# Router gates of a mixture-of-experts block: one scratch row in DRAM for each expert, or sixteen copies of it

## The chip, the cores and the metric

The kernel runs on the 8 cores of one Trainium2 chip. Each core takes 16 of the 128 batch elements, 1024 tokens of width 128, and all cores hold the same weights; they exchange nothing. The metric is the device time in microseconds of the slowest core.

## What is computed

A gated block: cross-attention and a feed-forward part, each added to the residual. The reference, cut to what matters:

```python
x = x + tanh(g_xattn[0]) * xattn(layernorm(x), ctx, ctx, mask, wq, bq, wk, bk, wv, bv)
x = x + tanh(g_ffn[0])   * ffn(layernorm(x), gate_w, expert_bias, w1, w2, w3, sw1, sw2, sw3)

def ffn(x, ...):                                  # E = 16 experts, TOP_K = 4, width 128
    router_logits = x @ gate_w.T
    _, sel = top_k(router_logits + expert_bias, TOP_K)
    rw = softmax(take_along_axis(router_logits, sel, -1))
    g = zeros((T, E)).at[arange(T)[:, None], sel].add(rw)
    for e in range(E):                            # every expert for every token, times its gate
        routed = routed + g[:, e:e + 1] * swiglu(x, w1[e], w2[e], w3[e])
    return swiglu(x, sw1, sw2, sw3) + routed
```

## The kernel before

Everything is held in SBUF in fp32, split in a high and a low part where a matmul needs both. One hand-written list of steps, `schedule()`, sets the order of the instructions on all five engines; each engine walks the list and emits its own part of a step. Attention comes first, in quarters of 256 tokens. The feed-forward part runs in two chunks of 512 tokens. A chunk has 17 `ffn` steps, 16 experts and the shared expert, and tokens lie along the free dimension there, hidden units on the 128 partitions.

One `ffn` step of an expert goes through the engines in this way. TensorE forms both up projections (six matmuls, L457 to L459), ScalarE applies silu (L699), VectorE multiplies the two (`probs_h`, L940), GpSimd multiplies by the expert's gate (`probs`, L1020), ScalarE and VectorE split the product into `u_h` (L616) and `u_l` (L810), and TensorE adds the down projection (three matmuls, L438 to L441). The down projection of a step stands three steps behind the up projections. The hidden buffers have two slots and `u_h`, `u_l` three, so a late gate holds up VectorE and TensorE within about three steps.

The gate of expert e is one number for each token, and it is wanted on all 128 partitions, since tokens are along the free dimension. So the gates go through DRAM (step `gateT`). TensorE transposes them, ScalarE puts them into `gateTr`, 16 partitions (one for each expert) of 512 tokens in the storage of `xnT`. SP writes them to `gate_scr` (L396), waits until they have landed, and reads them back into `gate_b` [128 partitions, 16 experts, 512 tokens] (L408), with every row read by all 128 partitions. The read is cut into five DMAs by `GATE_GROUPS`:

```python
GATE_GROUPS = ((0, 1), (1, 3), (3, 7), (7, 11), (11, EXPERTS))
```

So the groups have 1, 2, 4, 4 and 5 experts, 256 KB of SBUF for each expert and 4 MB for a chunk. GpSimd waits for a group ahead of the group's first expert only. In chunk 0 the step `gateT` stands in the last quarter of attention, ahead of the first expert, and the groups from the third on also wait until the weights' staging area, which shares `gate_b`'s memory, is free. In chunk 1 it stands ahead of `ffn` step 15 of chunk 0, and each group waits until chunk 0 has used its experts.

Of the kernel before, what the change touches and what calls it, by code (L numbers as in the profile page):

```python
# [12 lines left out]
F32 = mybir.dt.float32  # L13
# [10 lines left out]
EXPERTS, TOP_K = 16, 4  # L24
BATCH = BATCH_ALL // CORES
TOKENS = BATCH * SEQ
# [5 lines left out]
CHUNKS = ((0, 2), (2, 4))  # L32
# [5 lines left out]
VCOLS = 2 * DH + 1  # L38
STEPS = EXPERTS + 1
RING = 4  # L40

GATE_GROUPS = ((0, 1), (1, 3), (3, 7), (7, 11), (11, EXPERTS))
WARM = 7
# [78 lines left out]
def after(eng, sem, count):  # L122

    if count > 0:
        eng.wait_ge(sem, count)


def build(nc, x, ctxT, mask, pack_a, pack_b, w1T, w2T, w3T, out):
    with ExitStack() as ctx:
        def sb(name, shape, dt=F32):  # L130
            return ctx.enter_context(nc.sbuf_tensor(name, shape, dt))

        def sem(name):
            return ctx.enter_context(nc.semaphore(name))

        def sems(name, n):
            return [sem(f"{name}{i}") for i in range(n)]
# [2 lines left out]
        out_t = out.rearrange("b s d -> (b s) d").rearrange("(t p) d -> p t d", p=128)  # L140
        mask_scr = nc.dram_tensor("mask_scr", [2, TOKENS], F16, kind="Internal").ap()
        q_scr, k_scr = (nc.dram_tensor(n, [128, 2, TOKENS], F16, kind="Internal").ap() for n in ("q_scr", "k_scr"))
        gate_scr = nc.dram_tensor("gate_scr", [EXPERTS, TOKENS], F32, kind="Internal").ap()


        pack_a_s, pack_b_s = sb("pack_a_s", list(pack_a.shape)), sb("pack_b_s", list(pack_b.shape))
# [1 line left out]
        for pack, widths in ((pack_a_s, PACK_A), (pack_b_s, PACK_B)):  # L148
            at = 0
            for name, width in widths.items():  # L150
# [33 lines left out]
        maxT_s = sb("maxT_s", [2 * QB * GROUPS * 2, QUARTERS, 128], F16)  # L184
        probs, probs_h, probs_l = (sb(n, [128, RING, 512], dt)
                                   for n, dt in (("probs", F32), ("probs_h", F16), ("probs_l", F16)))
        prob, prob_h, prob_l = ([m[:, i, :] for i in range(RING)] for m in (probs, probs_h, probs_l))
        inv_sum = sb("inv_sum", [128, TILES, PAIRS, 2])
# [10 lines left out]
        gateTr = xnT[0:EXPERTS, :]  # L199


        CH = QT * max(b - a for a, b in CHUNKS)
# [5 lines left out]
        gate_b = sb("gate_b", [128, EXPERTS, CH])  # L208
# [19 lines left out]
        def out_bank(t):  # L228
            return Y[0] if t % 2 else O
# [7 lines left out]
        d_max, d_scr = sems("d_max", QUARTERS), sem("d_scr")  # L237
# [31 lines left out]
        def tile_slice(part):  # L269
            return slice(part[0] * QTILES, part[1] * QTILES)  # L270

        def cols(part):
            return slice(part[0] * QT, part[1] * QT)
# [4 lines left out]
        def late(part):  # L278
            return slice(cols(part).start - width(PROJ[0]), cols(part).stop - width(PROJ[0]))
# [20 lines left out]
        def probs_done(eng, f):  # L300


            if f < 2:
                eng.wait_ge(pv_mm, 2 * TILES - RING + 2 * f + 2)
                eng.wait_ge(p_lo, 2 * TILES - 1 + f)
# [11 lines left out]
        def half_tiles(c, half):  # L317
            a = CHUNKS[c][0] * QTILES + half * QTILES
            return slice(a, a + QTILES)
# [8 lines left out]
        def spread_maxima(eng, q):  # L328

            eng.wait_ge(m_c, q + 1)  # L330
            eng.dma_start(
                q_diag[SROWS:KROWS, diag_slot(q), :, :, :].rearrange("h b g (a j) s -> h (b g a) (j s)", j=2),
                maxT_s[:, q, :]).then_inc(d_max[q], 16)
# [3 lines left out]
        @block.sync  # L337
        def _(sp):
            def load_x(i):
                sp.dma_start(x_s[:, tile_slice(CHUNKS[i]), :], x_t[:, tile_slice(CHUNKS[i]), :]).then_inc(d_x[i], 16)  # L340

            def load_ctx(i):
                sp.dma_start(ctx_s[:, cols(PROJ[i])], ctxT[:, cols(PROJ[i])]).then_inc(d_ctx[i], 16)

            def load_weights(n):
                a, b = PIECES[n]
                for w_in, w, landed in ((w1_in, w1T, d_w1[n]), (w3_in, w3T, d_w3[n])):
                    sp.dma_start(w_in[:, a:b, :], w.rearrange("p (e i) -> p e i", i=128)[:, a:b, :]).then_inc(landed, 16)

            load_x(0)  # L350
            load_ctx(0)
            sp.dma_start(mask_s[:, :], mask).then_inc(d_mask, 16)
            load_ctx(1)
            load_x(1)
            load_weights(0)
            load_weights(1)

            sp.wait_ge(c_mask, 3)
            for r, m in ((0, mask_h), (1, mask_l)):
                sp.dma_start(mask_scr[r].rearrange("(b s) -> b s", s=SEQ), m[:, :]).then_inc(d_mask_scr, 16)  # L360
            sp.wait_ge(d_mask_scr, 32)
            sp.wait_ge(z_stack, 2)
            sp.dma_start(k_stack[TERMS * 32:SROWS, :, :],
                         mask_scr.unsqueeze(1).to_broadcast([2, GROUPS, TOKENS])).then_inc(d_mask_k, 16)
            load_ctx(2)
            load_weights(2)
            load_weights(3)

            for step, n, *more in schedule():
                if step in ("q_rest", "k_rest"):  # L370

                    done, through, both, scr = (
                        (q_lo, d_q_scr, q_hl, q_scr) if step == "q_rest" else (k_lo, d_k_scr, k_hl, k_scr))
                    sp.wait_ge(done, n)
                    sp.dma_start(scr[:, :, cols(PROJ[n])], both[:, :, late(PROJ[n])]).then_inc(through, 16)
                if step in ("q_stack", "k_stack"):

                    through, landed, stack, scr, terms = (
                        (d_q_scr, d_q, q_stack, q_scr, (0, 0, 1)) if step == "q_stack" else
                        (d_k_scr, d_k, k_stack, k_scr, (0, 1, 0)))  # L380
                    at = cols(PROJ[n])
                    sp.wait_ge(through, 16 * n)
                    for r, part in enumerate(terms):
                        sp.dma_start(stack[32 * r:32 * r + 32, :, at],
                                     scr[:, part, at].rearrange("(g p) n -> p g n", p=32)).then_inc(landed, 16)
                if step == "maxT" and n > 1:
                    spread_maxima(sp, n)
                if step == "w2_load":

                    sp.wait_ge(d_max[1], 16)  # L390
                    sp.dma_start(w2_in[:, :, :], w2T.rearrange("p (e i) -> p e i", i=128)).then_inc(d_w2, 16)
                if step == "gateT":

                    at = cols(CHUNKS[n])
                    sp.wait_ge(g_c, n + 1)
                    sp.dma_start(gate_scr[:, at], gateTr[:, at]).then_inc(d_scr, 16)  # L396
                    sp.wait_ge(d_scr, 16 * (n + 1))
                    for experts, landed in zip(GATE_GROUPS, d_gate):
                        group = slice(*experts)
                        if n == 0 and group.stop * CH > EXPERTS * CH - STAGED:  # L400

                            sp.wait_ge(w_lo, 2 * len(PIECES))
                            if group.stop * CH > EXPERTS * CH - STAGED // 3:
                                sp.wait_ge(w2_lo, len(PIECES))
                        if n > 0:

                            sp.wait_ge(f_gated, EXPERTS * (n - 1) + group.stop)
                        sp.dma_start(gate_b[:, group, :], gate_scr[group, at].partition_broadcast(128)).then_inc(landed, 16)  # L408
                if step == "out":
                    for half in range(2):  # L410
                        at = half_tiles(n, half)
                        sp.wait_ge(y_out, 2 * n + half + 1)
                        sp.dma_start(out_t[:, at, :], out_s[:, at, :]).then_inc(d_out, 16)
            sp.wait_ge(d_out, 2 * 16 * len(CHUNKS))

        @block.tensor
        def _(pe):
# [49 lines left out]
            for step, n, *more in schedule():  # L467
# [67 lines left out]
                if step == "pv":  # L535
# [10 lines left out]
                    for r in range(PAIRS // 2):  # L546
                        pair = PAIRS // 2 * half + r
                        dst = bank[out_bank(t)][:, pair * 2 * VCOLS:(pair + 1) * 2 * VCOLS]
                        hi, lo = (m[n % RING][:, r * 128:(r + 1) * 128] for m in (prob_h, prob_l))
                        pe.matmul(dst, hi, v_h[:, t, pair, :], start=True, stop=False)  # L550
# [54 lines left out]
        def _(act):  # L605
# [12 lines left out]
            for step, n, *more in schedule():  # L618
# [46 lines left out]
                if step == "st":  # L665
                    act.wait_ge(st_mm, n + 1)

                    after(act, p_lo, n + 1 - RING)
                    act.activation(prob[n % RING][:, :], bank[H1[n % 2]][:, :], ACT.Exp, scale=SCALE)  # L669
                    after(act, pv_mm, n + 1 - RING)  # L670
# [410 lines left out]
```

## Time and profile before

| | us |
|---|---|
| time, median of 3 runs | 180.41 (180.33 to 181.91) |
| span of the profiled execution, slowest core (7) | 182.6 |
| spans of the 8 cores in it | 166.3 to 182.6 |
| TensorE matmuls busy | 134.8 (74%) |
| VectorE busy | 125.2 (69%) |
| GpSimd busy | 97.2 (53%) |
| ScalarE busy | 84.2 (46%) |
| the line that has most of the chain that ended last | GpSimd's gate multiply, L1020, 10% |

The page gives no device time of the profiled execution beside its span. A span counts from a core's first instruction to its last. The times in the views are counted from the first instruction of the core in question. A row of waits says which engine waited, for whom, how long in all and how often. In a timeline the bracket at the end of a row is the idle time of the engine before the instruction, with what ended it.

### The profile page before, as it was taken

To read this page: it belongs to the slowest core of one execution; us is meant where nothing else is said; L and a number is where in the kernel's file an instruction comes from. 1 tells how busy PE (TensorE), PEld (TensorE's weight loads), DVE (VectorE), ACT (ScalarE), POOL (GpSimd) and SP (SyncE) were. 2 spreads that over 40 slices of the span, in tenths; PEclk is the share of its full clock that TensorE was granted. 3 is DMA by queue.
4 is the path that set the end of the run, shared out by engine and by line. 5 is a ranking of instruction groups with operands and counts; after the bars stand their busy time and mean duration, and the time that the engine had idled before them with its cause. 6 is when DMAs were issued, how large, how long until landed. Compare 5 with 4: busy or idle time off the path is not lost.

```text
span 182.6 us, 2561 instructions; the slowest of 8 cores (166.3 to 182.6 us)
## 1 busy us (share of the span) xinstructions
PE 134.8 (74%) x789; PEld 94.1 (52%) x789; DVE 125.2 (69%) x301; ACT 84.2 (46%) x161; POOL 97.2 (53%) x90
## 2 busy tenths in 40 slices
PE   6176376856496349949578499986997669999982
PEld 1034243335284227646246288754775446888850
DVE  0379998785789975988356566997772518677761
ACT  3043832482447666672363432443632625455531
POOL 4091594094582976719370563556633456576630
PEclk9966855555558555578999958999999996999999
DMA  3970753127330000002899559000079999940002
GB/s 92 270 202 7 200 182 83 59 87 145 111 143 4 0 9 0 0 12 26 116 126 149 138 119 245 3 0 0 7 72 144 147 192 147 183 100 0 0 0 57
DMA packets 11678, 16.33 MB, mean 89 GB/s; under 512 B 1130, under 2 KB 6250, under 8 KB 11538
## 3 DMA queue, kind: packets, MB, share of 16 engines
q1 hardware_dynamic: 11246, 15.40, 41.2%
q10 hardware_dynamic: 420, 0.79, 1.3%
q8 instruction: 6, 0.10, 0.2%
q14 instruction: 6, 0.05, 0.1%
HBM read 14.73 MB, written 1.38 MB: 88 GB/s over the span
## 4 chain that ended last, share of the span: by engine, by line
DVE 36%; PE 20%; issue 16%; POOL 12%; DMA 7%; ACT 6%; POOLq 1%; DVEq 0%; ACTq 0%
POOL probs L1020 10%; DVE u_l L810 5%; DVE probs_h L940 5%; ACT u_h L616 4%; DMA x_s<-in_x 4%; DVE row_max L893 4%; DMA q_diag<-maxT_s 3%; DVE q_diag L874 3%; PE bank L531 2%; PE bank L514 2%; DVE neg_max L899 2%; DVE xn L742 2%; DVE x L912 2%; PE bank L479 2%; PE bank L457 2%
## 5 line engine op out<-in xcount | busy, mean ns | idle before, releaser
L1020 POOL TENSOR_TENSOR probs<-probs_h,gate_b 128x512 f32<-128x512 f32 x32 | 46.0, 1446 | 41.2 <-DVE probs_h L940 23.4
L810 DVE TENSOR_TENSOR u_l<-probs,u_h 128x512 fp32r<-128x512 f32 x34 | 29.3, 865 | 24.1 <-ACT u_h L616 24.1
L616 ACT ACTIVATE u_h<-probs 128x512 fp32r<-128x512 f32 x34 | 21.3, 630 | 43.2 <-POOL probs L1020 42.5
L457 PE MATMUL bank<-x_h,w_h 128*128 128x512 f32 x68 | 29.7, 436 | 0.3
L458 PE MATMUL bank<-x_h,w_l 128*128 128x512 f32 x68 | 28.6, 421 | 0.0
L459 PE MATMUL bank<-x_l,w_h 128*128 128x512 f32 x68 | 28.5, 418 | 0.0
L940 DVE TENSOR_TENSOR probs_h<-probs_l,bank 128x512 f32<-128x512 f32 x32 | 21.8, 681 | 7.2 <-PE bank L459 6.2
L699 ACT ACTIVATE probs_l<-bank 128x512 f32<-128x512 f32 x34 | 19.9, 586 | 6.4 <-PE bank L459 3.7
L438 PE MATMUL bank<-u_h,w_h 128*128 128x512 f32 x34 | 14.7, 433 | 8.7 <-ACT u_h L616 8.7
L1004 POOL TENSOR_TENSOR probs_l<-probs,probs_h 128x512 f16<-128x512 f32 x16 | 18.2, 1160 | 0.4 <-ACT probs_h L671 0.4
L441 PE MATMUL bank<-u_l,w_h 128*128 128x512 f32 x34 | 15.2, 446 | 4.1 <-DVE u_l L810 3.8
L457 PEld LDWEIGHTS bank<-x_h,w_h 128*128 128x128 f32 x68 | 14.0, 205 | 3.2 <-issue 0.7
L458 PEld LDWEIGHTS bank<-x_h,w_l 128*128 128x128 f32 x68 | 14.0, 207 | 3.0
L459 PEld LDWEIGHTS bank<-x_l,w_h 128*128 128x128 f32 x68 | 13.8, 203 | 3.4
L439 PE MATMUL bank<-u_h,w_l 128*128 128x512 f32 x34 | 13.9, 408 | 0.0
L514 PE MATMUL bank<-k_stack,q_diag 98*128 98x64 f16 x128 | 8.7, 236 | 6.9 <-DVE q_diag L874 3.5
L438 PEld LDWEIGHTS bank<-u_h,w_h 128*128 128x128 f32 x34 | 6.7, 196 | 13.6 <-ACT u_h L616 11.1
L669 ACT ACTIVATE probs<-bank 128x512 f32<-128x512 f32 x16 | 9.6, 599 | 6.9 <-PE bank L531 6.8
L531 PE MATMUL bank<-q_diag,k_stack 100*64 100x256 f16 x64 | 8.9, 403 | 4.9 <-DMA q_diag<-maxT_s 4.0
L893 DVE TENSOR_REDUCE row_max<-bank 128x8 f32<-128x512 f32 x16 | 10.4, 686 | 2.9 <-PE bank L514 2.8
L514 PEld LDWEIGHTS bank<-k_stack,q_diag 98*128 98x128 f16 x128 | 7.0, 124 | 9.7 <-issue 5.3
L998 POOL TENSOR_TENSOR w_l<-gate_b,w_h 128x640 fp32r<-128x640 f32 (+2 forms) x8 | 10.9, 1396 | 2.0 <-ACT w_h L647 2.0
(118 smaller groups left out, 242.0 us busy)
## 6 DMA issues: line engine op xcount, KB each, us to landing
gate_b<-gate_scr SPq DMA_DIRECT2D x4, 1024.0 KB, 19.6
gate_b<-gate_scr SPq DMA_DIRECT2D x2, 1280.0 KB, 24.6
gate_b<-in_w2T SPq DMA_DIRECT2D x1, 1088.0 KB, 5.3
gate_b<-gate_scr SPq DMA_DIRECT2D x2, 512.0 KB, 9.8
gate_b<-in_w1T SPq DMA_DIRECT2D x2, 320.0 KB, 7.3
gate_b<-in_w3T SPq DMA_DIRECT2D x2, 320.0 KB, 7.5
x_s<-in_x SPq DMA_DIRECT2D x2, 256.0 KB, 7.0
gate_b<-gate_scr SPq DMA_DIRECT2D x2, 256.0 KB, 6.7
```

The source lines that it names most:

```text
L438: pe.matmul(bank[Y[c]][:, 0:CH], w2_h[:, w, :], u_h[f % 3][:, :], start=(s == 0), stop=False)
L457: pe.matmul(dst[:, :], hi[:, w, :], x2_h[:, at], start=True, stop=False)
L458: pe.matmul(dst[:, :], lo[:, w, :], x2_h[:, at], start=False, stop=False)
L459: pe.matmul(dst[:, :], hi[:, w, :], x2_l[:, at], start=False, stop=True).then_inc(done, 1)
L514: last = pe.matmul(dst[:, at:at + SEQ], q_diag[0:SROWS, n % (2 * QB), g, 2 * jp:2 * jp + 2, :], k_stack[0:SROWS, g, n * SEQ:(n + 1) * SEQ] ...
L616: act.activation(u_h[f % 3][:, :], gated_hid[f % 2][:, :], ACT.Copy).then_inc(f_uh, 1)
L699: act.activation(silu[f % 2][:, :], bank[H1[f % 2]][:, :], ACT.Silu).then_inc(f_silu, 1)
L810: dve.tensor_tensor(u_l[f % 3][:, :], gated_hid[f % 2][:, :], u_h[f % 3][:, :].bitcast(F32), ALU.subtract).then_inc(f_ul, 1)
L893: dve.tensor_reduce(row_max[:, n, :, :], bank[W[n % 2]].rearrange("p (g a n) -> p g a n", g=GROUPS, a=2), AX_X, ALU.max).then_inc(s_max, 1)
L940: dve.tensor_tensor(dst[:, :], silu[f % 2][:, :], bank[H3[f % 2]][:, :], ALU.mult).then_inc(f_hid, 1)
L1004: pool.tensor_tensor(prob_l[n % RING][:, :], prob[n % RING][:, :], prob_h[n % RING][:, :], ALU.subtract).then_inc(p_lo, 1)
L1020: pool.tensor_tensor(gated_hid[f % 2][:, :], hid[f % 2][:, :], gate_b[:, e, :], ALU.mult).then_inc(f_gated, 1)
```

## The change

The scratch becomes `[2 chunks, 16 copies, 16 experts, 512 tokens]`, 1 MB and not 64 KB. The write of a chunk puts each expert's row down 16 times: 512 KB leave the chip's SBUF and not 32 KB. In the read, partitions 0 to 7 read copy 0, partitions 8 to 15 copy 1, and so on. Since a group's experts now lie one behind the other in a copy, a partition's share of a group is one contiguous piece (2 to 10 KB) and not one piece of 2 KB for each expert.

```diff
+COPIES = 16
@@
-        gate_scr = nc.dram_tensor("gate_scr", [EXPERTS, TOKENS], F32, kind="Internal").ap()
+        gate_scr = nc.dram_tensor("gate_scr", [len(CHUNKS), COPIES, EXPERTS, TOKENS // len(CHUNKS)], F32,
+                                  kind="Internal").ap()
@@
                     at = cols(CHUNKS[n])
                     sp.wait_ge(g_c, n + 1)
-                    sp.dma_start(gate_scr[:, at], gateTr[:, at]).then_inc(d_scr, 16)
+                    sp.dma_start(gate_scr[n].rearrange("r e t -> e r t"),
+                                 gateTr[:, at].unsqueeze(1).to_broadcast([EXPERTS, COPIES, CH])).then_inc(d_scr, 16)
                     sp.wait_ge(d_scr, 16 * (n + 1))
@@
-                        sp.dma_start(gate_b[:, group, :], gate_scr[group, at].partition_broadcast(128)).then_inc(landed, 16)
+                        sp.dma_start(gate_b[:, group, :].rearrange("p e t -> p (e t)"),
+                                     gate_scr[n, :, group, :].rearrange("r e t -> r (e t)").unsqueeze(1).to_broadcast(
+                                         [COPIES, 128 // COPIES, (group.stop - group.start) * CH])).then_inc(landed, 16)
```

No instruction is added, taken away or moved on any engine; the number and the order of the DMAs stay too. On SP, around the gates of chunk 0 and of chunk 1, the program before has these rows (the number ahead is the place on the queue, then the line, the tile written and read, and the shape):

```order
28 L396 DMA gate_scr<-xnT 16x512
29 L408 DMA gate_b<-gate_scr 128x512
30 L408 DMA gate_b<-gate_scr 128x2x512
31 L408 DMA gate_b<-gate_scr 128x4x512 x2
32 L408 DMA gate_b<-gate_scr 128x5x512
33 L396 DMA gate_scr<-xnT 16x512
```

The changed program has these at the same places:

```order
28 L398 DMA gate_scr<-xnT 16x16x512
29 L411 DMA gate_b<-gate_scr 128x1x512
30 L411 DMA gate_b<-gate_scr 128x1x1024
31 L411 DMA gate_b<-gate_scr 128x1x2048 x2
32 L411 DMA gate_b<-gate_scr 128x1x2560
33 L398 DMA gate_scr<-xnT 16x16x512
```

Only the shapes differ: 16 times as many rows in the write, and one long row for each partition in the reads.

## Rows read from the trace of the kernel before

**Rows 1.** Spans and granted TensorE clock of five of the eight cores.

```profile
core 1: 180.7 us, clock 0.839
...
core 3: 180.8 us, clock 0.799
core 4: 179.7 us, clock 0.825
core 5: 166.3 us, clock 0.800
...
core 7: 182.6 us, clock 0.804
```

**Rows 2.** GpSimd's timeline on core 7: start, us, instruction, idle time before it.

```profile
89.91 1.26 POOL L1020 TENSOR_TENSOR probs<-probs_h,gate_b 128x512 f32<-128x512 f32 x1 [2.91 <-DMA gate_b<-gate_scr]
...
93.39 1.27 POOL L1020 TENSOR_TENSOR probs<-probs_h,gate_b 128x512 f32<-128x512 f32 x1 [0.78 <-DMA gate_b<-gate_scr]
...
100.75 2.49 POOL L1020 TENSOR_TENSOR probs<-probs_h,gate_b 128x512 f32<-128x512 f32 x2 [4.55 <-DMA gate_b<-gate_scr]
...
137.50 1.28 POOL L1020 TENSOR_TENSOR probs<-probs_h,gate_b 128x512 f32<-128x512 f32 x1 [2.68 <-DMA gate_b<-gate_scr]
141.15 2.52 POOL L1020 TENSOR_TENSOR probs<-probs_h,gate_b 128x512 f32<-128x512 f32 x2 [2.37 <-DMA gate_b<-gate_scr]
148.11 2.50 POOL L1020 TENSOR_TENSOR probs<-probs_h,gate_b 128x512 f32<-128x512 f32 x2 [4.45 <-DMA gate_b<-gate_scr]
```

**Rows 3.** GpSimd's waits on core 5 from 85 us on: total, times, longest.

```profile
POOL probs L1020 <- DMA gate_b<-gate_scr: 2.4, 1, 2.4
```

**Rows 4.** SP's timeline on core 7: start, us, issues of the gate DMAs.

```profile
80.99 0.32 SPq L396 DMA_DIRECT2D gate_scr<-xnT  x1
83.39 10.21 SPq L408 DMA_DIRECT2D gate_b<-gate_scr  x5
128.92 0.33 SPq L396 DMA_DIRECT2D gate_scr<-xnT  x1
130.59 5.61 SPq L408 DMA_DIRECT2D gate_b<-gate_scr  x5
```

**Rows 5.** The same timeline on core 5.

```profile
78.59 0.32 SPq L396 DMA_DIRECT2D gate_scr<-xnT  x1
80.53 8.94 SPq L408 DMA_DIRECT2D gate_b<-gate_scr  x5
119.90 0.33 SPq L396 DMA_DIRECT2D gate_scr<-xnT  x1
121.52 4.67 SPq L408 DMA_DIRECT2D gate_b<-gate_scr  x5
```

**Rows 6.** The same timeline on core 4, chunk 1.

```profile
130.08 5.02 SPq L408 DMA_DIRECT2D gate_b<-gate_scr  x5
```

**Rows 7.** Core 7 by windows: busy us of engines, PEclk, DMA share, GB/s.

```profile
90.00:95.00 5.00, 2.98 (x11) 1.66 (x11) 1.98 (x3) 2.30 (x5) 3.88 (x5) 1.00 1.06 149
...
105.00:110.00 5.00, 5.00 (x17) 4.22 (x16) 3.03 (x10) 1.75 (x3) 2.74 (x2) 0.50 0.70 127
```

**Rows 8.** Core 6 by windows.

```profile
90.00:95.00 5.00, 3.93 (x16) 2.34 (x15) 4.00 (x6) 3.43 (x8) 2.27 (x2) 1.00 1.00 142
```

**Rows 9.** Core 5 by windows, in chunk 1's reads.

```profile
125.00:130.00 5.00, 5.00 (x23) 4.00 (x22) 3.44 (x5) 2.24 (x5) 3.72 (x4) 1.00 1.02 281
135.00:140.00 5.00, 5.00 (x25) 4.15 (x24) 4.44 (x7) 2.81 (x6) 3.35 (x3) 1.00 0.89 112
```

**Rows 10.** Core 6 by windows, in the loading of inputs and weights.

```profile
6.00:9.00 3.00, 1.94 (x8) 1.22 (x8) 1.72 (x12) 1.70 (x4) 1.30 (x3) 1.00 0.91 259
```

**Rows 11.** Core 7 by windows, the same stretch.

```profile
6.00:9.00 3.00, 0.11 (x1) 0.14 (x2) 1.42 (x10) 0.00 (x0) 0.00 (x0) 0.92 1.01 296
```

**Rows 12.** DMA issues on core 7: count, KB each, us to landing.

```profile
q_scr<-q_hl SPq DMA_DIRECT2D x1, 256.0 KB, 2.4
...
gate_scr<-xnT SPq DMA_DIRECT2D x2, 32.0 KB, 2.0
```

**Rows 13.** DMA issues on core 5 in 121.4 to 121.8 us.

```profile
gate_b<-gate_scr SPq DMA_DIRECT2D x1, 256.0 KB, 3.9
```

## The prediction

> **What bounds the kernel now.** I read the spans of the cores first. They lie far apart: core 5 is done after 166.3 us, and cores 1, 3, 4 and 7 need 179.7 to 182.6 [rows 1]. All cores run the same program on as much data, so the slowest core's excess is waiting, and the metric is that core's.
>
> Next, GpSimd on core 7, the slowest. The gate multiply L1020 starts six times only when a gate DMA has landed: after 2.91, 0.78 and 4.55 us of idling in chunk 0 and after 2.68, 2.37 and 4.45 us in chunk 1, 17.7 us in all [rows 2]. These are the first three groups of each chunk, and the last two are never waited for. Core 5 waited once, for 2.4 us [rows 3]. In an `ffn` step everything behind L1020 (u_h, u_l, the down projection) hangs on it, so these waits come through.
>
> How much of a wait reaches the end, the two cores tell together. From the scratch write of chunk 0 to that of chunk 1, core 7 takes 128.92 - 80.99 = 47.9 us [rows 4], core 5 119.90 - 78.59 = 41.3 [rows 5]: 6.6 us more for 8.2 - 2.4 = 5.8 us more of waiting, a factor of 1.1. One reason for more than one: after the long wait core 7's TensorE runs at a granted clock of 0.50, which is 1.2 GHz, from 105 to 110 us [rows 7]. From chunk 1's write to the end it is 182.6 - 128.9 = 53.7 against 166.3 - 119.9 = 46.4: 7.3 us more for 9.5 us of waiting, a factor of 0.77.
>
> Then the rate of the reads. Core 7 gets 149 GB/s from 90 to 95 us [rows 7], core 6 in the same stretch 142 [rows 8]. A core that reads while its neighbour doesn't is twice as fast: core 5 issues its chunk 1 reads at 121.52 [rows 5] and moves 281 GB/s from 125 to 130 us; core 4 issues its own at 130.08 [rows 6], and core 5 falls to 112 [rows 9]. (Each core's clock starts with its own first instruction, so this alignment is good to a microsecond or so.) Is that just what two cores can draw together? No: while inputs and weights are loaded, cores 6 and 7 get 259 and 296 GB/s in the same three microseconds [rows 10, 11], 555 together and not 290. Those loads read each byte once, with every partition's bytes at a place of its own. The gate reads take 128 partitions through the same few 2 KB rows. So the slow case is two neighbouring cores that both hammer a few rows, and it is this pattern that the change spreads out.
>
> **The change part by part.** Nothing is moved or added on any queue; only the write and the reads change in what they cost.
>
> *The write.* Now it takes 80.99 to 83.39 = 2.4 us until the reads are issued in chunk 0, and 1.67 in chunk 1 [rows 4]. The new one moves 512 KB. A write of 256 KB from 128 partitions landed in 2.4 us, the present 32 KB in 2.0 (median) [rows 12], so at the least it is 0.4 us more. At the rate of the contested reads, 142 GB/s, 512 KB take 3.7 us more. I take +2.0, which is 512 KB at the 260 GB/s of plain traffic under contention, since the trace's nearest row of many bytes (12) is fast. SP waits for this landing, and queued behind it are the five reads, nothing else; GpSimd waits for those. So the write is on the path whenever the first group is.
>
> Here a rule of the Trainium skill speaks against the change. The rows show a write from 128 partitions only. SBUF — State Buffer, section Door 1: The DMA port swizzle, says that DMA bandwidth depends on how many of 16 ports the partitions reach, and partitions 0 to 15, where the gates lie, are on four of them. An estimate by that page is a quarter of its 435 GB/s, 4.8 us for the 512 KB, and the sum below would come out some 5 us higher. No run here shows it.
>
> *The reads.* The same 4 MB for a chunk. I take 260 GB/s for a core whose neighbour reads too [rows 10], and for the first group 4.3 us from issue to landing, between core 5's 3.9 alone [rows 13] and core 7's 89.91 - 83.39 = 6.5 now.
>
> Chunk 0 on core 7: reads issued at 83.4 + 2.0 = 85.4; first group at 89.7, where GpSimd has wanted it since 87.0, so the wait is 2.7 (2.91 now). Second group, 512 KB, 2.0 us later at 91.7; GpSimd was ready for it 2.7 us after its first multiply, so at 92.4: no wait. Third, 1 MB, 4.0 us later at 95.7; now GpSimd is ready at 96.2, without the 0.78 and with a start 0.2 earlier at 95.2: wait 0.5. Together 3.2 us for 8.2, saved 5.0, times 1.1: **-5.5 us**. The fourth and fifth come at about 100 and 105, ahead of their use as now.
>
> Chunk 1, counted from the write's issue: reads at 1.7 + 2.0 = 3.7, first group at 8.0, wanted at 134.82 - 128.92 = 5.9: wait 2.1 (2.68). Second at 10.0, wanted 1.3 us after the first multiply, at 9.3: 0.7 (2.37). Third at 14.0, wanted 2.5 us after that, at 12.5: 1.5 (4.45). Together 4.3 for 9.5, saved 5.2, times 0.77: **-4.0 us**. What is late next there is still the third group and then VectorE and TensorE, both busy in every step.
>
> Sum: 182.6 - 9.5 = 173.1 us of span. The profiled span lies 2.2 us above the median of 180.41, and I take that off: **170.9 us**, 5% faster. The other slow cores have the same pattern and gain alike; core 5 has nothing to gain and may lose the 2 to 4 us of the write, which leaves it at about 170 at worst, no later than the rest.
>
> **The rivals.**
>
> *The pair's limit stays* (slower). What slows two neighbours may not be the shared rows but any gate-like burst from both. For it: one core alone reads the same rows at 281 GB/s, so a shared row as such isn't slow. Against it: the 555 GB/s of a pair in the loads. Then the reads stay as they are and each chunk begins 2.0 us later: 2.0 x 1.1 + 2.0 x 0.77 = +3.7, 184.1 us; with a write at 3.7, 187. The point from which it decides: now the third group is there 17.4 us after the issue of the reads. It must be there in 15.4 to make good the write, so with the first group unchanged the next 1.5 MB must come in 8.9 us, 177 GB/s. Below that the kernel is slower. Chance 0.13.
>
> *The copies collide* (slower). They lie 32 KB apart, and 16 streams that march in step at a power-of-two distance may fall on the same part of the memory, with different rows now. At 112 GB/s, the lowest gate rate of the trace [rows 9], the 1.5 MB take 3.1 us more than at 142; with the write 5.1 for each chunk, 9.5 in all: 190 us. Chance 0.07. DMA: Bandwidth & Descriptors, section Latency and other measured facts, of the Trainium skill has such a loss for row pitches from 2 MiB up and next to none at 512 KiB; by that, 32 KB would be harmless, and no run here shows it.
>
> *A slow write.* The reads gain as forecast, but the 16 source partitions hold the write to 3.7 us more, not 2.0: 1.7 x 1.87 = 3.2 us back, 174. At the skill page's estimate it would be some 176. Nothing in the trace speaks against it; a write of 256 KB at full speed used all partitions. Chance 0.15.
>
> *Nothing comes of it*, because the reads reach only about the 177 GB/s of the break-even: 180. Chance 0.07.
>
> **How the numbers follow.** The forecast has 0.58, its own range 167 to 173.5: at the ends of the write's price (+0.4 and +3.7 against +2.0) it moves by 3 either way, and no wait at all on core 7 would be 182.6 - 9.1 - 7.3 - 2.2 = 164. The measurement tells about 1% from no change. Faster by over 1% are the forecast and the slow write, 0.73; within 1% 0.07; slower by over 1% 0.20. For 8 in 10 the range goes from 166 to 185: it leaves out a part of the first rival, the second, and a small chance of a fuller gain.
>
> **What would show it.** In the changed kernel: the write lands about 4 us after its issue and not 2; reads of a core with a busy neighbour at 230 GB/s or more, with the slow-fast difference between neighbours gone; GpSimd's waits for gates at 6 to 8 us on the slowest core, nearly all for the first group of each chunk; the slow cores within some 4 us of core 5. The prediction is wrong if two neighbours still read at 140 to 150 GB/s each, or if the first group lands later than 9 us after the write's issue.

## The result and the profile after

The changed kernel takes 183.98 us (median, 183.63 to 184.11) against 180.95 us for the kernel before in the same comparison: a ratio of 1.0152, with a 95% interval of 1.0102 to 1.0201. A repeat on another chip gave 1.0142 [1.0078, 1.0207]. It is 1.5% slower, where 5% faster was forecast. The time lies inside the stated range, on the side that had a chance of 0.20.

The spans of the cores in the changed kernel's profiled execution (184.11 us, 1.9 us over its span):

```profile
core 0: 177.3 us, clock 0.794
core 1: 182.1 us, clock 0.775
...
core 4: 178.2 us, clock 0.761
core 5: 182.2 us, clock 0.756
core 6: 179.2 us, clock 0.800
core 7: 176.3 us, clock 0.816
```

The early core is gone: before, core 5 was done at 166.3 us [rows 1], now no core is done before 176.3. The slowest is where it was. Something that costs every core alike has come in, and something that cost some cores has gone.

The first is the write. SP's timeline on core 5 (start, us, issues of the gate DMAs):

```profile
82.53 0.31 SPq L398 DMA_DIRECT2D gate_scr<-xnT  x1
89.14 8.79 SPq L411 DMA_DIRECT2D gate_b<-gate_scr  x5
128.14 0.31 SPq L398 DMA_DIRECT2D gate_scr<-xnT  x1
134.75 3.87 SPq L411 DMA_DIRECT2D gate_b<-gate_scr  x5
```

From the write's issue to that of the reads it is 6.61 us in both chunks, where it was 2.40 and 1.67 [rows 4]. The page's last part (count, KB each, median us from issue to landing) has it too:

```profile
gate_b<-gate_scr SPq DMA_DIRECT2D x4, 1024.0 KB, 12.6
gate_b<-gate_scr SPq DMA_DIRECT2D x2, 1280.0 KB, 16.1
...
gate_scr<-xnT SPq DMA_DIRECT2D x2, 512.0 KB, 6.6
```

The second is the rate of the reads. By windows (span us; busy us of PE, PEld, DVE, ACT, POOL; PEclk, DMA share, GB/s), cores 6 and 7, each reading beside the other:

```profile
90.00:95.00 5.00, 0.50 (x1) 0.50 (x2) 0.52 (x1) 0.63 (x1) 2.40 (x3) 0.54 0.97 217
```

```profile
90.00:95.00 5.00, 3.29 (x9) 2.55 (x10) 2.16 (x4) 2.83 (x7) 4.01 (x5) 0.66 1.02 241
```

That is 217 and 241 GB/s where it was 142 and 149 [rows 7, 8]. So both effects of the change came as forecast in kind. What the sum of them did, GpSimd's timeline on core 5 shows (start, us, instruction, idle time before it and its releaser):

```profile
87.05 0.71 POOL L970 TENSOR_TENSOR rs<-ve,mhalf 128x2 f32<-128x2 f32 x1
87.83 0.58 POOL L981 TENSOR_TENSOR shift<-neg_mean,rs 128x2 f32<-128x2 f32 x1
94.09 1.26 POOL L1025 TENSOR_TENSOR probs<-probs_h,gate_b 128x512 f32<-128x512 f32 x1 [5.68 <-DMA gate_b<-gate_scr]
95.31 0.69 POOL L970 TENSOR_TENSOR rs<-ve,mhalf 128x2 f32<-128x2 f32 x1
96.08 0.71 POOL L981 TENSOR_TENSOR shift<-neg_mean,rs 128x2 f32<-128x2 f32 x1
...
140.50 1.26 POOL L1025 TENSOR_TENSOR probs<-probs_h,gate_b 128x512 f32<-128x512 f32 x1 [6.47 <-DMA gate_b<-gate_scr]
```

One wait of 5.68 us for the first group stands where there were three (2.91, 0.78, 4.55) [rows 2]. Queued behind the waiting multiply is GpSimd's part of the next layer norm (L970, L981). All waits of GpSimd on core 5 for the gates (total, times, longest), and TensorE's longest kind of wait there:

```profile
POOL probs L1025 <- DMA gate_b<-gate_scr: 13.2, 3, 6.5
```

```profile
PE bank L443 <- ACT u_h L621: 9.8, 2, 5.1
```

Waiting fell from 17.7 us to 13.2 on the slowest core, where 6 to 8 was expected. Each chunk now begins with one wait long enough to run TensorE dry: two waits of its down projection hold 9.8 us. The windows of core 5 show what follows:

```profile
90.00:95.00 5.00, 0.94 (x5) 0.46 (x3) 0.66 (x1) 0.00 (x0) 0.91 (x1) 0.88 0.73 156
95.00:100.00 5.00, 3.94 (x10) 3.09 (x11) 2.81 (x4) 3.38 (x7) 4.30 (x5) 0.50 1.02 269
```

From 90 to 95 us TensorE is busy for 0.94 us, VectorE for 0.66 and ScalarE not at all; then TensorE comes back at a granted clock of 0.50, 1.2 GHz.

### The profile page after: what moved, and what is told of

It is laid out like the page before. It is cut to its first block, busy times and chain, and to the rows that moved or that the text cites. A ratio compares the mean times of both kernels' runs of the same rounds, so it can differ in the third digit from the quotient of the medians.

```text
span 182.1 us, 2561 instructions; the slowest of 8 cores (176.3 to 182.2 us)
## 1 busy us (share of the span) xinstructions
PE 135.2 (74%) x789; PEld 96.7 (53%) x789; DVE 126.0 (69%) x301; ACT 84.1 (46%) x161; POOL 98.1 (54%) x90
## 4 chain that ended last, share of the span: by engine, by line
DVE 36%; PE 25%; issue 14%; POOL 11%; ACT 6%; DMA 6%; DVEq 0%; POOLq 0%; ACTq 0%
POOL probs L1025 10%; DVE probs_h L945 5%; DVE u_l L815 5%; DVE row_max L898 4%; ACT u_h L621 4%; DMA x_s<-in_x 3%; DVE q_diag L879 3%; PE bank L462 3%; DMA q_diag<-maxT_s 3%; PE bank L463 3%; PE bank L464 2%; PE bank L536 2%; PE bank L519 2%; DVE xn L747 2%; DVE neg_max L904 2%
## 5 line engine op out<-in xcount | busy, mean ns | idle before, releaser
L1025 POOL TENSOR_TENSOR probs<-probs_h,gate_b 128x512 f32<-128x512 f32 x32 | 47.0, 1481 | 39.5 <-DVE probs_h L945 22.2
L462 PE MATMUL bank<-x_h,w_h 128*128 128x512 f32 x68 | 30.5, 448 | 0.0
L463 PE MATMUL bank<-x_h,w_l 128*128 128x512 f32 x68 | 29.4, 432 | 0.0
L464 PE MATMUL bank<-x_l,w_h 128*128 128x512 f32 x68 | 29.2, 429 | 0.0
L464 PEld LDWEIGHTS bank<-x_l,w_h 128*128 128x128 f32 x68 | 14.4, 211 | 3.6
L463 PEld LDWEIGHTS bank<-x_h,w_l 128*128 128x128 f32 x68 | 14.5, 214 | 3.1
L444 PE MATMUL bank<-u_h,w_l 128*128 128x512 f32 x34 | 14.4, 422 | 0.0
L519 PEld LDWEIGHTS bank<-k_stack,q_diag 98*128 98x128 f16 x128 | 7.2, 126 | 10.4 <-issue 5.5
L898 DVE TENSOR_REDUCE row_max<-bank 128x8 f32<-128x512 f32 x16 | 10.4, 686 | 2.2 <-PE bank L519 2.1
```

Of the source, the lines that this page charges most:

```text
L462: pe.matmul(dst[:, :], hi[:, w, :], x2_h[:, at], start=True, stop=False)
L463: pe.matmul(dst[:, :], lo[:, w, :], x2_h[:, at], start=False, stop=False)
L464: pe.matmul(dst[:, :], hi[:, w, :], x2_l[:, at], start=False, stop=True).then_inc(done, 1)
L519: last = pe.matmul(dst[:, at:at + SEQ], q_diag[0:SROWS, n % (2 * QB), g, 2 * jp:2 * jp + 2, :], k_stack[0:SROWS, g, n * SEQ:(n + 1) * SEQ] ...
L898: dve.tensor_reduce(row_max[:, n, :, :], bank[W[n % 2]].rearrange("p (g a n) -> p g a n", g=GROUPS, a=2), AX_X, ALU.max).then_inc(s_max, 1)
L1025: pool.tensor_tensor(gated_hid[f % 2][:, :], hid[f % 2][:, :], gate_b[:, e, :], ALU.mult).then_inc(f_gated, 1)
```

## The experiments

No kernel leaves work out. Ratios are to the kernel before on the same chip. Between chips they differ by more than on one: the best kernel has 0.9353 on chip 12 and 0.9477 on chip 7, so a difference of a point between rows of two chips tells little. "Write" is the time from the write's issue to the reads', in us, the median over the cores and both chunks; a dash stands where the write is that of the kernel before.

| kernel | chip | copies | write | ratio [95%] |
|---|---|---|---|---|
| changed, again | 7 | 16 | 6.6 | 1.0142 [1.0078, 1.0207] |
| one copy, long rows | 12 | 1 | 1.6 | 0.9504 [0.9453, 0.9555] |
| 16 written, one read | 12 | 16 | 6.6 | 1.0086 [1.0029, 1.0143] |
| 16, from 128 partitions | 12 | 16 | 2.9 | 0.9739 [0.9683, 0.9795] |
| 2 interleaved | 9 | 2 | 1.9 | 0.9557 [0.9499, 0.9616] |
| 4 interleaved | 12 | 4 | 2.6 | 0.9615 [0.9560, 0.9670] |
| 8 interleaved | 9 | 8 | 3.9 | 0.9830 [0.9767, 0.9893] |
| 32 copies | 12 | 32 | 12.0 | 1.0646 [1.0452, 1.0840] |
| before, rows 2112 B apart | 9 | 1 | - | 0.9636 [0.9570, 0.9702] |
| before, rows 4352 B apart | 9 | 1 | - | 0.9750 [0.9639, 0.9861] |
| before, one row per DMA | 9 | 1 | - | 0.9660 [0.9594, 0.9727] |
| 4, first copy ahead, finer groups, again | 7 | 4 | 1.6 (first copy) | 0.9477 [0.9437, 0.9516] |

**Are the 16 copies needed, and what does their write cost?** One kernel keeps the new layout with a single copy that all 128 partitions read. Another keeps the changed kernel's write and lets all partitions read copy 0.

```
-COPIES = 16
+COPIES = 1
-sp.dma_start(gate_scr[n].rearrange("r e t -> e r t"), gateTr[:, at].unsqueeze(1).to_broadcast([EXPERTS, COPIES, CH]))
+sp.dma_start(gate_scr[n, 0], gateTr[:, at])
-    gate_scr[n, :, group, :].rearrange("r e t -> r (e t)").unsqueeze(1).to_broadcast([COPIES, 128 // COPIES, ...])
+    gate_scr[n, 0, group, :].rearrange("e t -> (e t)").partition_broadcast(128)
```

> One copy of the gates, laid out by chunk, expert and token: the write is 32 KB again, and each of the 128 partitions reads one contiguous piece of 2 to 10 KB from the same rows. It separates the two things that the change did to the reads. Theory A, the copies lifted the rate of neighbours from 140 to 225-245 GB/s: here the rate of two neighbours stays at 140-150, the write takes 1.7 to 2.4 us, and the time is that of the kernel before, 181 us within 1%. Theory B, the long contiguous pieces did it: neighbours read at 225 GB/s or more with the cheap write, GpSimd's waits for gates fall to some 5 us on the slowest core and the time is about 172 us.

The second has only the last of these three changes:

> The write of all 16 copies stays, but every partition reads copy 0. It prices the write by itself. If the write costs 4.2 to 4.9 us for each chunk and the reads behave as before the change (theory A), this is the kernel before plus 4.5 x 1.1 + 4.5 x 0.77 = 8.4 us, 189 us, and neighbours read at 140-150 GB/s. If long rows did it (theory B), it is the changed kernel again, 184 us.

The first took 174.55 us against 183.28. Its cores 6 and 7, both reading:

```profile
90.00:95.00 5.00, 4.34 (x17) 2.91 (x17) 3.76 (x7) 2.42 (x6) 3.44 (x3) 1.00 1.04 246
```

```profile
90.00:95.00 5.00, 3.51 (x13) 1.96 (x13) 2.75 (x5) 3.48 (x9) 2.57 (x3) 1.00 1.00 247
```

246 and 247 GB/s, from one copy: shared rows are not what slowed the pair. The second took 184.99 us, 10.4 more than the first, and differs from it in the write alone: 6.6 us and not 1.6 on the slowest cores, twice, 10.0 us. So the write's wait reaches the end in full. Beside the changed kernel it also shows that the 16 copies, once written, buy nothing: reading one of them is no slower (1.0086 against 1.0142 and 1.0152).

**Is it the bytes or the 16 partitions that make the write slow?** One kernel holds the gates eight times over, on all 128 partitions (VectorE writes the eightfold gates ahead of the transposes), and writes the same 512 KB from there.

```
+dve.tensor_tensor(gate_w.rearrange("p t (r e) -> p t r e", r=8), gexp[:, ts, :].unsqueeze(2)..., ginv..., ALU.mult)
-gate_scr[n].rearrange("r e t -> e r t"), gateTr[:, at].unsqueeze(1).to_broadcast([EXPERTS, COPIES, CH])
+gate_scr[n].rearrange("(k r) e t -> (r e) k t", r=8), gateTr[:, at].unsqueeze(1).to_broadcast([128, COPIES // 8, CH])
```

> The changed kernel with its 16 copies and its reads, but the gates are transposed eight times over, so that they lie on 128 partitions, and the write takes two copies from each. VectorE's last router operation writes 512 columns and not 64 (about 0.5 us more, on the path, once a chunk). Theory P (ports): the write of the same 512 KB takes 1 to 1.5 us of packets and lands within 3.5 us of its issue, not 6.6; the time falls by 3.1 x 1.87 less 0.5 x 1.87, to about 179 us. Theory H (the memory is slow to take it): it still lands after some 6.6 us, and the time is 184-185 us.

The median landing:

```profile
gate_scr<-xnT SPq DMA_DIRECT2D x2, 512.0 KB, 3.0
```

3.0 us for 6.6, with equal bytes: it is the number of source partitions. The kernel took 0.9739 of before, some 7.4 us less than the changed one for about 3.7 us less in each chunk's write. With 32 copies from 16 partitions:

```
-COPIES = 16
+COPIES = 32
```

> The changed kernel with 32 copies in the place of 16, each read by four partitions. The source pattern of the read is then 32 x 4. Theory P (blocks of eight neighbouring partitions for an engine press two engines on a port; blocks of four don't): 8 KB packets take 309 ns and the rate is over 300 GB/s, 400 and more when the neighbour is done. Theory M (many copies 32 KB apart collide in the memory): still 220-245 GB/s. The write by the port theory: 32 packets of 302 ns, 1.6 + 31 x 0.333 = 11.9 us from issue to the reads, 5.3 more than with 16; the time is about 5.3 x 1.87 - 2 = 8 us above the changed kernel, a ratio of 1.06.

```profile
gate_scr<-xnT SPq DMA_DIRECT2D x2, 1024.0 KB, 12.0
```

By copies the time from write to reads is 1.6, 1.9, 2.6, 3.9, 6.6 and 12.0 us for 1, 2, 4, 8, 16 and 32: 0.33 us for each further copy, some 98 GB/s. The trace's packets of the write, 2 KB each, take 302 ns in the median; 16 in a row are 4.8 us. SBUF — State Buffer, section Door 1: The DMA port swizzle, of the Trainium skill says that partitions 0 to 15 sit on four of the 16 ports and gives 104 GB/s measured for them; the 98 GB/s here agree with that.

**Does the count of copies or their pattern limit the reads?** The changed kernel's reads come to no more than 269 GB/s in any stretch of 5 us on any core. Core 5 still moves only 251 from 105 to 107 us, when its neighbour is nearly done:

```profile
105.00:107.00 2.00, 2.00 (x15) 1.68 (x13) 2.00 (x5) 0.69 (x2) 0.90 (x1) 1.00 1.00 251
```

 These kernels have fewer copies, which partitions take in turn (p reads copy p mod C) and not in blocks:

```
-.unsqueeze(1).to_broadcast([COPIES, 128 // COPIES, ...])
+.unsqueeze(0).to_broadcast([128 // COPIES, COPIES, ...])
```

> Four copies, and partition p reads copy p mod 4. The write is 128 KB from the same 16 partitions. Write theory P (four of 16 SBUF ports feed it: 16 packets for an engine at 302 ns each in the changed kernel): four packets for an engine, 1.2 us, so 6.6 - 12 x 0.3 = 3.0 us from issue to landing. Write theory H (the memory takes the rows slowly, or a fixed cost of many rows): over 4 us. Reads: if spreading over copies is what helps, four copies already give over 200 GB/s to neighbours, and the time is that of the changed kernel less 3.6 us twice, times 1.1 and 0.77: 184 - 6.7 = 177 us. If 16 separate streams are needed, the rate is 150-180 and the time 180-182.

> As the four interleaved copies, but two: partition p reads copy p mod 2, the write is 64 KB, two packets for each engine, so it lands 0.6 us earlier than with four (2.6 us), at about 2.0. If two copies are enough to keep neighbours apart (over 280 GB/s each, where one copy with long rows had 225 to 275 and four had 300 and more), the time is 0.6 x 1.87 = 1.1 us below four copies, a ratio of about 0.955. If the number of copies matters, neighbours stay at 230-270 and the ratio is that of one copy, 0.95 to 0.96.

> Eight interleaved copies from the 16 source partitions: the read's source pattern is 16 x 8 as in the changed kernel, where it was 32 x 4 for four copies. Theory P for the reads (with 16 blocks of 8 each engine fills eight neighbouring partitions, so two engines press on one SBUF port at a time): the rate is capped at 220-245 GB/s, for a core alone too, with packets of 8 KB at 550 ns and not 309. Theory M (16 copies 32 KB apart collide in the memory, or too many streams): with eight copies read by every engine in turn the rate is above 300 alone, as with four. The write, eight packets of 302 ns, lands in 4.2 us. By P the ratio is about 0.99, by M about 0.97.

In a stretch of its reads core 5 moved, with four copies, with eight, and with 32 in blocks of four partitions:

```profile
95.00:100.00 5.00, 4.25 (x19) 3.30 (x18) 4.07 (x7) 3.13 (x7) 3.16 (x3) 1.00 0.93 393
```

```profile
95.00:100.00 5.00, 5.00 (x25) 4.01 (x23) 4.07 (x8) 2.65 (x5) 3.18 (x3) 1.00 1.01 236
```

```profile
95.00:100.00 5.00, 4.23 (x11) 3.34 (x12) 3.10 (x4) 3.38 (x7) 4.31 (x5) 0.50 0.98 376
```

Packets of 8 KB take 309 ns in the median with four copies and with 32, and 547 to 601 ns, by core, with eight interleaved and with sixteen in blocks. The two slow patterns are those whose outermost size is 16 (16 x 8 partitions); outermost 32, 64 or 128 is fast. So neither the count of copies nor the 32 KB between them does harm, and the idea that copies collide is refuted. That with 16 outside each of the 16 DMA engines gets eight partitions in a row, and two engines then meet on a port, is an inference: the trace doesn't say which partition a packet goes to. DMA: Bandwidth & Descriptors, section The descriptor swizzle, of the Trainium skill gives for a plain transfer to 128 partitions a split in which every engine writes one port of its own; no run here shows the split itself.

Four copies with one row per DMA:

```
-GATE_GROUPS = ((0, 1), (1, 3), (3, 7), (7, 11), (11, EXPERTS))
+GATE_GROUPS = tuple((e, e + 1) for e in range(EXPERTS))
```

> Four interleaved copies, but one DMA for each expert, so that every piece is 2 KB as in the kernel before, and GpSimd waits for each expert by itself. It takes the long pieces away and leaves the copies. If copies alone would have relieved the neighbours, they read at over 250 GB/s each; if the length of the piece is what counts, they stay at 140-180 GB/s, and the time is near that of the kernel before (ratio 0.98 to 1.0, with less waiting for the last expert of a group).

0.9685 [0.9630, 0.9741], against 0.9615 for long rows on another chip: no difference that can be told. The same with one copy:

> One copy laid out by chunk, expert and token, one DMA for each expert, so every piece is 2 KB: neither copies nor long pieces. With four copies and the same short pieces neighbours read at 200 to 350 GB/s each. If the copies did that, here they are back at 140-150 and the ratio is about 0.99 (the cheap write, single experts to wait for). If it is the order of the pieces (before, each partition's descriptors stepped through four or five rows 4 KB apart), neighbours read at 220 or more with one copy too, and the ratio is 0.95 to 0.97.

0.9504 [0.9343, 0.9665], as with long rows. So length of row isn't the cause either.

**Then what in the old layout was slow?** What is left is that its rows lay 4096 B apart. One kernel keeps the scratch of before and reads one row per DMA; two keep the kernel before and change only the distance, by a padding or by a layout by chunk.

```
+GATE_GROUPS = tuple((e, e + 1) for e in range(EXPERTS))
```

> The kernel before, its scratch with rows 4 KB apart, but one DMA for each expert, so that within a DMA all partitions read one 2 KB row. Theory S (stepping from row to row within a DMA is what hurts): neighbours read at 200 GB/s and more, ratio 0.95 to 0.955 as with one copy and one DMA for each expert in the chunk-major layout. Theory D (the 4 KB distance of the rows hurts, as the descriptors of two cores meet in the same part of the memory): neighbours stay at 140-150 GB/s; since several of these DMAs are in flight, ratio 0.98 to 1.0.

```
-gate_scr = nc.dram_tensor("gate_scr", [EXPERTS, TOKENS], ...)
+gate_scr = nc.dram_tensor("gate_scr", [EXPERTS, TOKENS + 64], ...)
```

> The kernel before with 64 more columns in the scratch, so a group's rows lie 4352 bytes apart and not 4096; groups and order stay. Theory S: nothing changes, ratio 1.0, neighbours at 140-150 GB/s. Theory D: neighbours at 200-270 GB/s, ratio 0.95 to 0.96.

```
+gate_scr = nc.dram_tensor("gate_scr", [len(CHUNKS), EXPERTS, TOKENS // 2 + 16], ...)
```

(The write and the reads of the last one take their chunk's half by its number; that is cut here.)

> The kernel before with the scratch split by chunk and 16 columns more, so a group's rows lie 2112 bytes apart; the pieces stay 2 KB, and a partition still steps from row to row. Theory S: ratio 1.0, 140-150 GB/s. Theory D: ratio 0.95 to 0.96 and 200-270 GB/s. If 4352 is slow and 2112 fast, it is the spread of a group over the memory that counts.

Core 7 in the same window: 4096 B apart with one row per DMA, 4352, and 2112.

```profile
90.00:95.00 5.00, 4.35 (x17) 2.66 (x16) 3.75 (x7) 3.15 (x7) 2.86 (x2) 1.00 0.98 133
```

```profile
90.00:95.00 5.00, 4.07 (x16) 2.71 (x17) 3.87 (x6) 2.75 (x6) 1.80 (x2) 1.00 0.85 192
```

```profile
90.00:95.00 5.00, 4.05 (x15) 1.96 (x13) 3.84 (x5) 3.35 (x8) 3.69 (x4) 1.00 0.84 228
```

Core 6 has 137, 175 and 248 GB/s in these. The first run keeps the slow pair though each DMA reads only one row, and the other two read faster with nothing changed but the distance (and with it where each row lies). So the distance is what slows the reads. Which part of the memory it concerns, no run shows; that 4352 lies between 4096 and 2112 speaks for a gradual effect. A core alone feels it too. Core 4 with rows 2112 B apart, in chunk 1's reads, when its neighbour moves 7 GB/s:

```profile
125.00:130.00 5.00, 5.00 (x23) 4.10 (x22) 3.83 (x6) 3.08 (x8) 3.04 (x3) 1.00 1.05 399
```

That is 399 GB/s where the kernel before, alone as well, had 281 [rows 9].

The slow rate is only half of the story, though. The first run reads at the old rate, 133 and 137 GB/s, and still gains 3.4%. On its slowest core, 1, GpSimd's waits for gates are down from 17.7 us to

```profile
POOL probs L1020 <- DMA gate_b<-gate_scr: 6.6, 3, 3.6
```

What it changed is the grain: SP issues one expert's 256 KB at a time, and a multiply waits for its own expert and not for a group of up to 1.25 MB. Which of the two counts, no run separates. But a large part of what the slow reads cost came from the coarse groups. With fast reads finer groups gain nothing that can be told (0.9504 for one copy both ways, above).

**Can a version with copies do better?** These write copy 0 and read the first group from it ahead of the others; the third of them also splits the groups finer (experts 1, 1, 1, 2, 3, 4, 4).

```
+sp.dma_start(gate_scr[n, 0], gateTr[:, at]).then_inc(d_scr, 16)
+sp.dma_start(gate_scr[n, 1:].rearrange("r e t -> e r t"), ...).then_inc(d_scr2, 16)
+if group.start == GATE_GROUPS[1][0]:
+    sp.wait_ge(d_scr2, 16 * (n + 1))
```

> Four copies with the interleaved read, but copy 0 is written first (32 KB) and the first group is read from it alone as soon as it has landed; the other three copies are written meanwhile and the groups from the second on wait for them. What is left with four copies is the wait for the first group (2 to 3.6 us on the slow cores). The write ahead of it falls from 2.6 to 1.7-2.0 us, so 0.7 us for each chunk: 0.7 x 1.87 = 1.3 us, a ratio of 0.955 against 0.96. If the second write delays the first group's read or the second group, it is no better than four copies.

0.9507 [0.9449, 0.9566] with four copies and the old groups: 1.1 points under those without it, which ran on another chip.

> Two interleaved copies, copy 0 written and the first group read from it ahead of the second copy. Two copies had 0.956 and four with the first ahead 0.951; the write of the second copy is 32 KB and not 96 KB, so the second group may start some 0.6 us earlier, but neighbours read a little slower than with four. I expect a ratio of 0.945 to 0.955, the same as four copies within the measurement.

0.9474 [0.9355, 0.9593] with two. With four and the finer groups:

> Four copies with the first ahead, and groups of 1, 1, 1, 2, 3, 4 and 4 experts in the place of 1, 2, 4, 4 and 5, so that GpSimd waits for less data at a time in the beginning. What is left of waits for gates on the slow cores was 2 to 4.7 us, half of it for the second group. If that goes, the ratio is 0.94 to 0.945; if two more DMAs for SP to issue and the shorter pieces cost as much, it stays at 0.95.

0.9353 [0.9236, 0.9471], and in the repeat 0.9477 [0.9437, 0.9516], which can't be told from the old groups' 0.9507. The finer groups alone, on one copy:

> One copy in the chunk-major layout, long pieces, groups of 1, 1, 1, 2, 3, 4 and 4 experts. The write is back at 1.6 to 2.4 us, and nothing is written ahead or behind. One copy had ratios of 0.950 with five groups; four copies with the first ahead and these finer groups 0.935. If the finer groups are what gave that, this is at 0.935 to 0.94 too; if the copies' faster reads were needed, 0.945 to 0.95.

0.9587 [0.9517, 0.9658]: no gain by themselves, against 0.9504 with the old groups on another chip. The last two runs repeat the changed kernel and the best one side by side:

> The changed kernel, unaltered, beside the kernel before on this chip: a ratio of 1.01 to 1.02, with the write at 6.6 us from issue to the reads and neighbours at 220-245 GB/s.

> Four copies with the first ahead and finer groups, again, on the chip of the changed kernel: a ratio of 0.935 to 0.95 to the kernel before.

183.94 and 172.17 us against 181.73. On core 7 of the best kernel, one of its two slowest, GpSimd's waits for the gates are down to

```profile
POOL probs L1031 <- DMA gate_b<-gate_scr: 0.7, 1, 0.7
```

(the other, core 4, has 1.8 us). With the waits nearly gone this is about what the gates can give at all: 9.6 us. The plain one copy, 0.9504, gets nearly all of it, and its interval overlaps.

## Why the prediction was wrong

**What bounds the kernel: right in the place, wrong in the cause.** The waits of L1020 behind the pair's slow reads are what cost time, and curing them is worth 5%. But "128 partitions through the same few 2 KB rows" was not the reason. The step that compared the gate reads with the loads [rows 10, 11] left two differences in, shared rows and their distance, and took the first. One copy at another distance reads at 246 GB/s beside a busy neighbour. So the copies were a cure for something that wasn't the matter. What sped up the reads was the new layout's distance of 2048 B, which came along with them.

**The write: mis-sized, and this alone turns the sign.** Taken +2.0 us, bound +3.7, measured +4.2 in chunk 0 (6.6 against 2.4) and +4.9 in chunk 1: 9.1 us in all, where the sum had 4.0. The row chosen as nearest had half the bytes and 128 partitions, not 16, and the bound came from reads. With a write of 3.0 us from 128 partitions the same reads make the kernel 2.6% faster. Measured against the kernel that differs in the write only, its price is 10.4 us. A slow write should have been the forecast and not a rival with 0.15. By the prediction's estimate from SBUF — State Buffer, section Door 1: The DMA port swizzle, of the Trainium skill, 4.8 us for the bytes, this term would have had the right size; 16 packets of 302 ns are 4.8 us too.

**The reads: right in kind, 7 to 17% short.** 260 GB/s taken, 217 and 241 measured on cores 6 and 7. The pattern with 16 outermost has a limit of its own, but one copy's pair had no more than 246 and 247 in the same stretch, so the 260 was too high for it as well. The first group's multiply starts 5.0 and 5.8 us after the reads' issue on core 5 (89.14 to 94.09, 134.75 to 140.50), where 4.3 was taken. Counted from the write's issue that is 11.6 and 12.4 us: the prediction had named 9 us as the sign of being wrong.

**Waits into time: the factors held, or nearly.** Core 5 of the one-copy kernel never waits for a gate, so it shows what is left without waits:

```profile
78.58 0.32 SPq L398 DMA_DIRECT2D gate_scr<-xnT  x1
118.18 0.32 SPq L398 DMA_DIRECT2D gate_scr<-xnT  x1
```

```profile
core 5: 164.6 us, clock 0.813
```

That is 39.6 us from write to write and 46.4 from the second write to the end. In chunk 0 the slowest core of the kernel before is 8.3 us above this with 8.2 us of waiting, that of the changed kernel 6.0 above it with 5.7: a microsecond of waiting costs a microsecond, in three waits or in one. In chunk 1 it is 7.3 us for 9.5 (0.77) before, and 7.7 for 7.5 after, while the other cores of the changed kernel have 0.63 to 0.83. There a long first wait may cost more than several short ones, since it runs TensorE dry; this is argued, not shown. So the forecast's 7.5 us of waiting became 13.2, nearly all of it came through, and a third cause is a core whose first write happened to stand at 82.5 us and not at 81.0.

**The level: 2.2 us taken off without a ground.** In every execution that has both, the device time lies 1.7 to 2.9 us above the span of its slowest core (184.11 against 182.2 in the changed kernel). So the span of 182.6 belongs to a time of some 184.5 by estimate, not to 180.4. It was a long execution: the slowest cores of the other executions of the kernel before have 177.9 to 182.8 us, half of them 179.6 or less. Its 17.7 us of waiting are presumably more than is usual, and the prediction took both the saved waits and the excess of that execution off. It also explains how the slowest core's waiting could fall by 4.5 us and the time rise by 3.0: a long execution is compared with a usual one, and their spans are nearly equal, 182.6 and 182.2. The kernel whose waits are nearly gone takes 172.2 us. That is more than the 170.9 forecast with 7.5 us of waits left, and than the 164 given for no wait at all. Its gain of 9.6 us is the forecast's 9.5, which so was out of reach for a kernel that still waits for 7.5 us, whatever the write.

**The rivals.** "The pair's limit stays" gave 184.1 us, which is what was measured, but by luck: the pair's limit didn't stay (217 and 241 GB/s, not 142 and 149), and its write was 2.0 us dearer, not 4.2 to 4.9. The break-even of 177 GB/s was passed, yet the kernel is slower, since that sum used a write of +2.0. The copies don't collide, as the run with 32 shows. "A slow write" came true in its mechanism, but gave 174 us: its write cost 1.7 us more than the forecast's in each chunk, where the measured one costs 2.2 and 2.9 more, and it kept the forecast's gain from the reads and its level. What was expected to be seen in the profile: the neighbours' rates at 230, nearly (217 and 241); waits of 6 to 8 us, no (13.2); the write at about 4 us, no (6.6).

## What to carry to other kernels

When neighbouring cores read one pattern at half the rate of another, change one property at a time (shared bytes, row length, distance of rows) before paying for a cure: here a padding or a layout by chunk gave 2.5 to 5% at no cost, and the write of the 16 copies ate it. Waiting for smaller pieces gave 3.4% with the reads as slow as ever. Price a DMA from few partitions by a transfer from as few, not by one of as many bytes, and treat what stands ahead of the first use as on the path in full. If copies are wanted, put 32 or more outermost in the reads, and write the copy that is needed first ahead of the rest. And take the level of the kernel before from many executions: one long profiled execution has more waiting than the usual one, and its excess must not be subtracted beside the waits that the change saves.

## What the runs showed of the hardware

- Two neighbouring cores (6 and 7, 90 to 95 us) that each read rows of the scratch into 128 partitions get 133 to 149 GB/s each with rows 4096 B apart, 175 and 192 at 4352, and mostly 215 to 248 at 2048 or 2112. A core alone had 281 at 4096 and 399 at 2112. DMA: Bandwidth & Descriptors, section Latency and other measured facts, of the Trainium skill reports a loss for row pitches from 2 MiB up and next to none at 512 KiB, for another pattern (a row of its own for each partition); for rows that all partitions share, the runs here show a loss at 4 KB.
- A copy more in a write from 16 partitions costs 0.33 us; 512 KB take 6.6 us from 16 partitions and 3.0 from 128.
- Reads whose pattern has 16 outermost stay under 280 GB/s in every stretch of 5 us, on every core; those with 32 reach 376 and 393. The packets of 8 KB take 547 to 601 ns and 309.
- 32 copies, 32 KB apart, read no slower for that distance.
